# Routing tokens to experts in half tiles of 64 rows: a vision transformer layer on one core

## The chip, the cores and the metric

The kernel runs on one core of one Trainium2 chip. The metric is the device time of one execution in microseconds, as the median of several runs.

## The reference, cut to what matters

The input is 32 images of 3 x 96 x 96; patches of 16 x 16 give 36 tokens an image, 1152 in all, of width 256. After the patch embedding and a causal attention with sigmoid (16 heads of 16), each followed by what is below, a layer norm gives `xf`, and this is computed for every token:

```
scores = softmax(xf @ gate_w.T)                    # 8 experts
_, idx = top_k(scores + gate_b, 2)                 # each token takes 2
w      = take_along_axis(scores, idx)
h      = silu((xf @ w1[e] + b1[e]) * (xf @ w3[e] + b3[e]))   # 256 -> 352
y      = sum over the two e of w * (h @ w2[e] + b2[e])       # 352 -> 256
z      = the same form with shared weights sw1, sw3, sw2     # all tokens
out    = layernorm(xf + y + z)
```

## The kernel before, in words

One program per engine, each written out in order and tied to the others by semaphores. It has four parts.

1. **Embedding** (to about 26 us): the patches and the weights come in by DMA; float32 values are split into a rounded part and a rest, and TensorE multiplies in three single-pass products.
2. **Attention**, 16 pairs of images: L1164 makes the scores, L1174 transposes the values, L1189 applies them. L1164 uses 64 x 36 pieces of TensorE's array, L1189 pieces of 128 x 32, each writing its own PSUM partitions, the neighbours in turn.
3. **Routing** (`find_slots`, `positions`, `find_tokens`, `find_experts`, `find_rows` on VectorE, L974 to L1028) between the units of the shared expert (`shared_up`, `shared_gate`, `shared_down`). Each pair of token and choice gets a slot. An expert's slots begin at a multiple of 128, so that each tile of 128 slots belongs to one expert. `positions` makes, for each of 2 x 9 groups of 128 pairs, a table `at_pos` (128 x 128) that says which slot within its tile each has; `slot_tokens` (L1350) multiplies the tables on TensorE and finds, for every slot, its token. `eid` holds each tile's expert. With 2304 pairs and 8 experts, R = 25 tiles always suffice (L52), and all 25 are always computed.
4. **The routed tiles.** For tile `r` GpSimd gathers 128 rows of `h_rows` by an indirect DMA (L537), TensorE transposes them (`x_transpose`, L1227), ScalarE copies them to `xT` and a rounded `x_hi`, VectorE makes the rest `x_lo`. `up` multiplies by `w3s` in float32 (L1239) and by `w1` in six single-pass products of `x_hi`, `x_lo`, `w1_hi`, `w1_lo` (L1243 to L1249). `gate` on VectorE adds the biases from `b13` (L932) and multiplies (L942), ScalarE applies silu (L711), TensorE transposes `hid` (L1258), `down` multiplies by `w2s`, whose last row is the bias (L1271), VectorE copies the result (`keep_y`, L949) and GpSimd scatters it to `y_rows` (L545). At the end SP reads `y_rows` back and the sums and the second norm follow.

The order of the routed stage is fixed by `step` on each engine. TensorE's step `r` is `up(r)`, `x_transpose(r + 1)`, `hid_transpose(r - 1)`, `down(r - 2)`; VectorE's is `gate(r)`, with `x_lo` of `r + 1` inside, and `keep_y(r - 2)`. Steps 4 to 23 are a loop with two steps in its body on TensorE, VectorE and ScalarE. PSUM banks, `xg`, `xT`, `hid`, `hidT` and `yb` exist twice. Where an instruction needs a tile's expert, the engine first loads the number from `eid` in SBUF into a register (`value_load`: L1232 and L1262 on TensorE, L927 on VectorE).

GpSimd is in order as well: gather `r`, then scatter `r - 5`. SP's queue, after all loads, waits for the last scatter (L434).

## Time and profile before

| | us |
|---|---|
| runs of the kernel before, median (lowest to highest of 3) | 222.99 (222.53 to 223.34) |
| the profiled execution, its own time | 223.68 |
| its span (first to last instruction) | 221.9 |
| TensorE matmul busy | 207.5 (93%) |
| VectorE busy | 126.2 (57%) |
| ScalarE busy | 106.4 (48%) |
| GpSimd busy | 92.2 (42%) |
| granted TensorE clock, mean | 0.989 of full |

The span is one execution seen by the hardware profiler. Matmuls are pipelined and overlap, and a record's duration holds its way through the array too: what one costs in a row of them is the distance between starts. Stages by time: embedding to 26, attention to 66, routing and shared expert to 98, routed tiles to 197, end to 222.

### The profile page before, as it was taken

The numbers are of one execution on the slowest core, as the hardware profiler recorded it, in microseconds if no ns is written. First come the engines' busy times: TensorE is split into PE (matmuls) and PEld (weight loads), VectorE is DVE, ScalarE is ACT, GpSimd is POOL, SyncE is SP. The second block draws the span as 40 slices with busy tenths as digits, with TensorE's granted clock in tenths as the row PEclk, the third lists the DMA queues.
The fourth block names the chain that finished last, engine by engine and source line by source line (L and its number), as shares of the span: only waits on it lengthen the run. The fifth ranks groups of instructions, "written<-read, shape, count | busy, mean of one in ns | idle before, by whom it ended". The sixth has DMA issues, their size and how long they took to land.

```text
span 221.9 us, 5675 instructions
## 1 busy us (share of the span) xinstructions
PE 207.5 (93%) x1834; PEld 166.3 (75%) x1835; DVE 126.2 (57%) x366; ACT 106.4 (48%) x241; POOL 92.2 (42%) x132
## 2 busy tenths in 40 slices
PE   8889989998999999999999999999999999999770
PEld 7889866776766557776888888888888888887550
DVE  2789445454448879745464654645646556341672
ACT  5857697665562533144673443444435444321041
POOL 7700297666671000322355444554554533331061
PEclk9999999999999999999999999999999999999995
DMA  6999736565448860100122222122122221012934
GB/s 185 357 372 369 245 85 183 140 173 154 133 135 278 277 242 0 47 27 24 47 74 72 71 58 81 50 71 71 49 69 71 61 81 47 24 70 75 324 124 146
DMA packets 20103, 28.63 MB, mean 129 GB/s; under 512 B 2002, under 2 KB 16563, under 8 KB 20083
## 3 DMA queue, kind: packets, MB, share of 16 engines
q1 hardware_dynamic: 17684, 21.82, 30.4%
q0 software_dynamic: 2400, 6.56, 9.6%
q8 instruction: 12, 0.20, 0.4%
q14 instruction: 7, 0.06, 0.1%
HBM read 22.74 MB, written 5.64 MB: 128 GB/s over the span
## 4 chain that ended last, share of the span: by engine, by line
PE 68%; issue 9%; POOL 9%; DVE 7%; DMA 3%; ACT 1%; SPq 0%; DVEq 0%; POOLq 0%
PE ps_hi L1271 15%; PE ps_lo L1239 13%; PE ps_lo L1297 6%; PE ps_lo L1249 4%; PE ps_hi L1316 4%; PE ps_lo L1243 4%; PE ps_lo L1245 4%; PE ps_hi L1258 4%; POOL w_lo L517 3%; PE ps_hi L1189 3%; PE ps_lo L1164 2%; PE ps_hi L1227 2%; DMA yg<-y_rows 2%; PE ps_hi L1174 2%; PE ps_hi L1215 2%
## 5 line engine op out<-in xcount | busy, mean ns | idle before, releaser
L537 POOL DMA_INDIRECT xg<-h_rows,idx x25 | 24.4, 975 | 57.8 <-PE ps_hi L1227 36.7
L932 DVE TENSOR_TENSOR work<-ps_lo,scratch 128x352 f32<-128x352 f32 x50 | 23.9, 520 | 42.2 <-PE ps_lo L1249 42.2
L1271 PE MATMUL ps_hi<-w2s,hidT 128*128 x150 | 36.4, 380 | 0.0
L545 POOL DMA_INDIRECT y_rows<-yb,dest x25 | 24.7, 986 | 25.6 <-DVE yb L949 25.6
L1239 PE MATMUL ps_lo<-w3s,xT 128*128 x100 | 33.8, 459 | 0.4 <-ACT xT L703 0.4
L1271 PEld LDWEIGHTS ps_hi<-w2s,hidT 128*128 128x128 f32 x150 | 26.8, 191 | 2.7
L703 ACT ACTIVATE xT<-ps_hi 128x256 f32<-128x256 f32 x25 | 9.6, 382 | 36.1 <-PE ps_hi L1227 36.1
L1297 PE MATMUL ps_lo<-h1T,sw 128*128 128x384 f32 (+1 forms) x72 | 25.5, 493 | 0.3 <-DVE work L960 0.3
L598 ACT ACTIVATE scratch<-ps_lo 36x576 f32<-36x576 f32 x32 | 20.6, 645 | 10.5 <-PE ps_lo L1164 10.0
L1239 PEld LDWEIGHTS ps_lo<-w3s,xT 128*128 128x128 f32 x100 | 18.7, 189 | 7.2 <-issue 0.6
L1243 PE MATMUL ps_lo<-w_lo,x_hi 128*128 x50 | 22.8, 457 | 0.0
L711 ACT ACTIVATE work<-work 128x352 f32<-128x352 f32 x25 | 12.4, 496 | 16.1 <-DVE work L942 16.1
L1297 PEld LDWEIGHTS ps_lo<-h1T,sw 128*128 128x128 f32 (+1 forms) x72 | 12.4, 181 | 8.4 <-issue 3.0
L1245 PE MATMUL ps_lo<-w_hi,x_hi 128*128 x50 | 16.0, 321 | 0.0
L517 POOL TENSOR_TENSOR w_lo<-w1s,w_hi 128x352 fp32r<-128x352 f32 x16 | 14.5, 939 | 0.1
L827 DVE TENSOR_TENSOR scratch<-ps_hi,small_t 128x128 f32<-128x128 f32 x32 | 7.7, 282 | 10.2 <-PE ps_hi L1174 10.2
L667 ACT ACTIVATE work<-ps_lo,small_t 128x384 f32<-128x384 f32 (+1 forms) x9 | 5.2, 578 | 17.2 <-PE ps_lo L1297 17.2
L942 DVE TENSOR_TENSOR work<-work 128x352 f32<-128x352 f32 x25 | 13.0, 519 | 0.2
L949 DVE COPY yb<-ps_hi 128x256 f32<-128x256 f32 x25 | 10.5, 422 | 3.4 <-PE ps_hi L1271 3.4
L1258 PE MATMUL ps_hi<-ident,work 128*128 128x128 f32 (+1 forms) x75 | 12.3, 273 | 0.0
L1189 PE MATMUL ps_hi<-scratch 128*32 128x72 f32 x512 | 11.4, 229 | 0.8 <-ACT scratch L598 0.6
L1249 PE MATMUL ps_lo<-w_hi,x_lo 128*128 x50 | 12.2, 325 | 0.0
(187 smaller groups left out, 413.6 us busy)
## 6 DMA issues: line engine op xcount, KB each, us to landing
w1s<-in_w SPq DMA_DIRECT2D x8, 352.0 KB, 9.1
w3s<-in_w SPq DMA_DIRECT2D x8, 352.0 KB
scratch<-in_b SPq DMA_DIRECT2D x2, 1408.0 KB, 9.0
yg<-y_rows SPq DMA_DIRECT2D x9, 256.0 KB, 5.3
w2s<-in_w SPq DMA_DIRECT2D x8, 256.0 KB
wp<-in_wp_T SPq DMA_DIRECT2D x2, 864.0 KB, 8.1
wp<-in_wp_T SPq DMA_DIRECT2D x6, 272.0 KB, 4.6
h_rows<-resid SPq DMA_DIRECT2D x9, 128.0 KB, 2.1
```

The costliest lines, as they stand in the source:

```text
L517: nc.gpsimd.tensor_tensor(w1_lo[:, at], w1s[:, at], w1_hi[:, at], ALU.subtract).then_inc(w1_lo_ready, 1)
L537: nc.gpsimd.indirect_dma_start(out=xg[:, r % 2, :], out_offset=None, in_=h1_dram, in_offset=bass.IndirectOffsetOnAxis(ap=idx[:, r:r + 1], ...
L545: nc.gpsimd.indirect_dma_start(out=y_dram, out_offset=bass.IndirectOffsetOnAxis(ap=dest[:, r:r + 1], axis=0), in_=yb[:, r % 2, :], in_offs ...
L598: nc.scalar.activation(att[u][keys, :, queries].rearrange("k (p x) q -> k p x q", p=PAIRS), ps_lo[keys, PAIRS * u:PAIRS * (u + 1), 0:C * H ...
L932: v.tensor_tensor(dst, ps_lo[:, u * 2 + i, 0:HID], b13[:, bass.ds(e * H2 + i * HID, HID)], ALU.add).then_inc(done, 1)
L1239: mm(ps_lo[:, u * 2 + 1, 0:HID], xT[:, u, c * P:(c + 1) * P], w3s[:, c, bass.ds(e * HID, HID)], start=(c == 0), stop=(c == C - 1))
L1243: mm(ps_lo[:, u * 2, 0:HID], x_hi[:, u, c * P:(c + 1) * P], w1_lo[:, bass.ds(e * C * HID + c * HID, HID)], start=(c == 0), stop=False)
L1245: mm(ps_lo[:, u * 2, 0:HID], x_hi[:, u, c * P:(c + 1) * P], w1_hi[:, bass.ds(e * C * HID + c * HID, HID)], start=False, stop=False)
L1249: last = mm(ps_lo[:, u * 2, 0:HID], x_lo[:, u, c * P:(c + 1) * P], w1_hi[:, bass.ds(e * C * HID + c * HID, HID)], start=False, stop=(c == ...
L1258: last = nc.tensor.transpose(ps_hi[0:m, 1, j * P:(j + 1) * P], hid[:, u, s:s + m], ident[:, :])
L1271: last = mm(routed_y_bank(r), hidT[0:m, u, j, :], w2s[0:m, j, bass.ds(e * D, D)], start=(j == 0), stop=(j == NHC - 1))
L1297: last = mm(ps_lo[0:rows, 2 * u + j, 0:GT], sw13[:, c, at:at + rows], h1T[:, c, g * GT:(g + 1) * GT], start=(c == 0), stop=(c == C - 1))
```

## The change

An expert's slots now begin at a multiple of 64. Its full blocks of 128 lie in "pure" tiles as before. A remainder of at most 64 rows goes to half a tile; two such halves, of two experts, make a "mixed" tile, rows 0 to 63 of one, rows 64 to 127 of the other. There are R = 22 tiles, of which four, at the places 5, 9, 13 and 17 of the order, are mixed. `eid` says two experts for these, one for each half of the partitions.

- TensorE: in a mixed tile each matmul of `up` and `down` is two, for 64 output rows each, with its own expert's weights. `w1` is multiplied in float32 there (four products) and not in the six single-pass ones.
- SP loads what a mixed tile needs of the second expert, and both experts' `w1`, into `mix_w1`, `mix_w3` and `mix_w2` (room in `resid` and `h1T`). `w2` with its bias row is copied from `w2s`, which is in SBUF.
- VectorE: `gate` of a mixed tile adds the second expert's biases over all rows, waits, and then adds the first's over rows 0 to 63. `find_slots` and `find_experts` count in halves. The loop's body has four steps.
- TensorE's loop is written out.
- The nine tables `at_pos` of the second choices are made by GpSimd.

```diff
-    R = (TOP * TOK - E) // P + E
+    HALF = P // 2
+    R = -(-((TOP * TOK - E) // HALF + E) // 2)
+    MIXES = E // 2
+    PURE = R - MIXES
+    LOOP0, BODY, MIX_AT = 4, 4, 1
+    LOOP1 = LOOP0 + BODY * MIXES
+    MIX_POS = [LOOP0 + BODY * i + MIX_AT for i in range(MIXES)]
...
@@ SP, behind the loads of b13
+            sp.wait_ge(eid_ready, 1)
+            sp.wait_ge(weights_loaded, 16 * (3 * E + 1))
+            for i, n in enumerate(MIX_POS):
+                own = sp.value_load(eid[0:1, n:n + 1], min_val=0, max_val=E - 1)
+                e = sp.value_load(eid[HALF:HALF + 1, n:n + 1], min_val=0, max_val=E - 1)
+                if i:
+                    sp.wait_ge(mm1_done, MIX_POS[i - 1] + 1)
+                else:
+                    sp.wait_ge(h1_stored, 16 * NT)
+                    sp.wait_ge(y_ready, SF)
+                    sp.wait_ge(sup_done, UNITS - 1)
+                for at, w, x in ((mix_w1[:, 0], w1, own), (mix_w1[:, 1], w1, e), (mix_w3, w3, e)):
+                    sp.dma_start(at, w[bass.ds(x, 1)].rearrange("o (c p) n -> p (o c) n", p=P)).then_inc(mix_up_loaded, 16)
+                if i:
+                    sp.wait_ge(mm2_done, SF + MIX_POS[i - 1] + 1)
+                sp.dma_start(mix_w2[:, 0:NHC - 1, :], w2s[:, 0:NHC - 1, bass.ds(e * D, D)]).then_inc(mix_down_loaded, 16)
+                sp.dma_start(mix_w2[0:TAIL + 1, NHC - 1, :],
+                             w2s[0:TAIL + 1, NHC - 1, bass.ds(e * D, D)]).then_inc(mix_down_loaded, 16)
@@ GpSimd, ahead of the gathers
+            pool.wait_ge(lo_f_ready, 1)
+            for i in range(NT, TOP * NT):
+                nc.gpsimd.tensor_scalar(at_pos[:, i, :], iota_b[:, :], lo_f[:, i:i + 1], None,
+                                        ALU.is_equal).then_inc(later_pos_ready, 1)
@@ VectorE, gate
-            def gate(r, u):
+            def gate(r, u, mixed=False):
                 e = dve.value_load(eid[0:1, bass.ds(r, 1)], min_val=0, max_val=E - 1)
                 dve.wait_ge(mm1_done, r + 1)
                 if not isinstance(r, int) or r >= 1:
                     dve.wait_ge(gated_ready, r)
+                if mixed:
+                    other = dve.value_load(eid[HALF:HALF + 1, bass.ds(r, 1)], min_val=0, max_val=E - 1)
+                    for i, dst in enumerate((up1, up3)):
+                        v.tensor_tensor(dst, ps_lo[:, u * 2 + i, 0:HID], b13[:, bass.ds(other * H2 + i * HID, HID)],
+                                        ALU.add).then_inc(other_ready, 1)
+                    dve.wait_ge(other_ready, 2 * (r // BODY) if isinstance(r, int) else (r - MIX_AT) // 2)
                 for i, (dst, done) in enumerate(((up1, up1_ready), (up3, up3_ready))):
-                    v.tensor_tensor(dst, ps_lo[:, u * 2 + i, 0:HID], b13[:, bass.ds(e * H2 + i * HID, HID)],
-                                    ALU.add).then_inc(done, 1)
+                    rows = slice(0, HALF if mixed else P)
+                    v.tensor_tensor(dst[rows, :], ps_lo[rows, u * 2 + i, 0:HID],
+                                    b13[rows, bass.ds(e * H2 + i * HID, HID)], ALU.add).then_inc(done, 1)
@@ VectorE, find_slots
-                link(v.tensor_scalar(count_i[:, :], ps_hi[:, 2, NT * E:NT * E + E], float(P - 1), None, ALU.add))
-                link(v.tensor_scalar(room[:, :], count_i[:, :], -P, None, ALU.bitwise_and))
+                link(v.tensor_scalar(count_i[:, :], ps_hi[:, 2, NT * E:NT * E + E], float(HALF - 1), None, ALU.add))
+                v.tensor_scalar(room[:, 0, :], count_i[:, :], -P, None, ALU.bitwise_and)
+                link(v.tensor_scalar(room[:, 1, :], count_i[:, :], HALF, None, ALU.bitwise_and))
...
+                link(v.tensor_tensor(tend[:, :, :], sstart[:, :, :], room[:, :, :], ALU.add))
+                link(v.tensor_scalar(mixed_at[:, :], tend[:, 0, E - 1:E], float(PURE * P), None, ALU.max))
+                link(v.scalar_tensor_tensor(out=jump[:, :], in0=sstart[:, 1, :], scalar=mixed_at[:, :],
+                                            in1=tend[:, 0, :], op0=ALU.add, op1=ALU.subtract))
+                v.tensor_tensor(over[:, :, :], before_own, room[:, 0, :].unsqueeze(1).broadcast_to([P, NT, E]),
+                                ALU.is_ge)
...
+                link(v.tensor_tensor(over[:, :, :], over[:, :, :],
+                                     jump[:, :].unsqueeze(1).broadcast_to([P, NT, E]), ALU.mult))
+                link(v.tensor_tensor(place[:, :, :], place[:, :, :], over[:, :, :], ALU.add))
...
-                v.tensor_copy(lo_f[:, :], slot_lo[:, :])
+                v.tensor_copy(lo_f[:, :], slot_lo[:, :]).then_inc(lo_f_ready, 1)
...
             positions(0)
-            positions(1)
@@ TensorE, up (down likewise, in two matmuls for each of its three)
+                def halves(bank, c, own, other):
+                    for at, w in ((0, own), (HALF, other)):
+                        last = mm(ps_lo[at:at + HALF, bank, 0:HID], xT[:, u, c * P + at:c * P + at + HALF], w,
+                                  start=(c == 0), stop=(c == C - 1))
+                    return last
+
+                if mixed is not None:
+                    pe.wait_ge(mix_up_loaded, mixed * 12)
+                    for c in range(C):
+                        halves(u * 2 + 1, c, w3s[:, c, bass.ds(e * HID, HID)], mix_w3[:, c, :])
+                    for c in range(C):
+                        last = halves(u * 2, c, mix_w1[:, 0, c, :], mix_w1[:, 1, c, :])
+                    last.then_inc(mm1_done, 1)
+                    return
...
-                    if i % NT == 0:
-                        pe.wait_ge(at_pos_ready, i // NT + 1)
+                    if i == 0:
+                        pe.wait_ge(at_pos_ready, 1)
+                    elif i >= NT:
+                        pe.wait_ge(later_pos_ready, i - NT + 1)
...
-            with pe.Fori(LOOP0, LOOP1 - 1, 2) as r:
-                step(r, 0)
-                step(r + 1, 1)
...
+            for r in range(2, R):
+                step(r, r % 2, r - MIX_AT if r in MIX_POS else None, r - MIX_AT - 2 if r - 2 in MIX_POS else None)
```

## Rows read from the trace of the kernel before

**Rows 1.** Busy windows: stretch; length, busy us (count) per engine; TensorE clock, DMA share, GB/s.

```profile
10.00:26.00 16.00, 15.30 (x116) 15.09 (x115) 13.07 (x43) 10.89 (x20) 0.00 (x0) 1.00 1.04 356
...
104.00:194.00 90.00, 90.00 (x473) 76.24 (x473) 49.10 (x112) 42.04 (x124) 41.80 (x43) 1.00 0.20 61
```

**Rows 2.** Chain that ended last, in order of time: start, us, what.

```profile
108.14 1.18 PE ps_lo L1239 x4
...
109.97 0.33 PE ps_lo L1249 x2
...
110.84 1.30 PE ps_hi L1271 x6
...
112.14 1.19 PE ps_lo L1239 x4
...
192.01 1.18 PE ps_lo L1239 x4
```

**Rows 3.** Timeline, one step of the loop: start, us, engine, line, work [idle before].

```profile
114.43 0.96 DVE L932 TENSOR_TENSOR work<-ps_lo,scratch 128x352 f32<-128x352 f32 x2 [1.82 <-PE ps_lo L1249]
...
115.75 0.52 DVE L942 TENSOR_TENSOR work<-work 128x352 f32<-128x352 f32 x1
...
116.38 0.50 ACT L711 ACTIVATE work<-work 128x352 f32<-128x352 f32 x1 [0.58 <-DVE work L942]
...
117.63 0.35 PEld L1249 LDWEIGHTS ps_lo<-w_hi,x_lo 128*128 128x128 f32 x2
...
118.22 0.35 PEld L1258 LDWEIGHTS ps_hi<-ident,work 128*128 128x128 f32 x3
```

**Rows 4.** Timeline of TensorE, one pair of images in the attention.

```profile
56.26 0.66 PE L1164 MATMUL ps_lo<-scratch,hT_all 64*36 64x144 f32 x16
...
56.85 0.44 PE L1174 MATMUL ps_hi<-ident,hT_all 128*128 128x128 f32 x2
...
57.22 0.71 PE L1189 MATMUL ps_hi<-scratch 128*32 128x72 f32 x32
...
57.87 0.61 PE L1215 MATMUL ps_hi<-small_t,h1T 128*128 128x8 f32 x4
```

**Rows 5.** Register loads of VectorE (line L927): count, ns min/median/max.

```profile
L927 DVEq FUSED_REGOPS  x35: 46/190/206, 100.1 to 192.6; - x35
...
L927 DVEq TENSOR_LOAD <-eid x25: 300/306/550, 99.5 to 192.2; - x25
```

**Rows 6.** DMA issues: out<-in, queue, count, median us to landing.

```profile
xg<-h_rows,idx POOLq DMA_INDIRECT x25, 3.0
```

**Rows 7.** Timeline of VectorE: constants (first row), routing.

```profile
15.48 2.03 DVE L772 TENSOR_TENSOR first_lo<-wp,first_hi 128x864 fp32r<-128x864 f32 x2 [0.74 <-ACT first_hi L638]
...
80.00 0.17 DVE L977 TENSOR_SCALAR room<-count_i 128x8 int32<-128x8 int32 x1
...
80.72 0.23 DVE L981 TENSOR_TENSOR place<-ps_hi,sstart 128x72 f32<-128x72 f32 x1
...
83.70 0.61 DVE L960 SCALAR_TENSOR_TENSOR work<-ps_lo,small_t,work 128x384 f32<-128x384 f32 x1
...
84.23 3.01 DVE L1008 TENSOR_SCALAR scratch<-iota_b,lo_f 128x128 bf16<-128x128 bf16 x18
```

**Rows 8.** Timeline of TensorE, routing stage.

```profile
84.87 2.74 PE L1297 MATMUL ps_lo<-h1T,sw 128*128 128x384 f32 x8
...
87.45 0.82 PE L1355 MATMUL ps_hi<-scratch 128*128 128x75 bf16 x18
...
95.96 0.38 PE L1227 MATMUL ps_hi<-ident,xg 128*128 128x128 f32 x2
```

**Rows 9.** GpSimd: groups of instructions (mean ns behind the comma), then the first gather.

```profile
L517 POOL TENSOR_TENSOR w_lo<-w1s,w_hi 128x352 fp32r<-128x352 f32 x16 | 14.5, 939 | 0.1
...
L477 POOL CAST iota_b<-iota_row 128x128 bf16<-128x128 int32 x1 | 0.3, 293 | 0.0
...
90.10 1.26 POOL L537 DMA_INDIRECT xg<-h_rows,idx  x1 [20.81 <-DVE idx L1017]
```

More of the change, by code:

```diff
@@ L50, in vit_layer @@
     DT = 3
-    R = (TOP * TOK - E) // P + E
+    HALF = P // 2
[5 more added lines that the diff above has]
+    MIX_POS = [LOOP0 + BODY * i + MIX_AT for i in range(MIXES)]
+    PURE_POS = [n for n in range(R) if n not in MIX_POS]
+    SLOT = [PURE + MIX_POS.index(n) if n in MIX_POS else PURE_POS.index(n) for n in range(R)]
     MIXED = (0, 1, 4)
@@ L58, in vit_layer @@
     GT = GRP * P
+    SF = 2 * GRP
     HC = [(s, min(P, HID - s)) for s in range(0, HID, P)]
@@ L205, in vit_layer @@
         count_i = sb("count_i", [P, E], I32)
-        room = sb("room", [P, E], I32)
-        cmp_c = sb("cmp_c", [P, E, E])
-        sstart = sb("sstart", [P, E])
-        tend = sb("tend", [P, E])
+        room = sb("room", [P, 2, E], I32)
+        cmp_c = route_f(2 * E * E).rearrange("p (i e j) -> p i e j", i=2, e=E)
+        sstart = sb("sstart", [P, 2, E])
+        tend = sb("tend", [P, 2, E])
+        mixed_at = sb("mixed_at", [P, 1])
+        jump = sb("jump", [P, E])
+        over = route_f(NT * E).rearrange("p (t e) -> p t e", e=E)
         slot_f = sb("slot_f", [P, TOP, NT])
@@ L793, in _ @@
             v.tensor_scalar(own_head[:, :], iota_f[:, 0:HPP], head_f[:, :], None, ALU.is_equal)
-            v.tensor_scalar(tile_at[:, :], iota_f[:, 0:R], float(P), None, ALU.mult)
+            link(v.tensor_scalar(half_at[:, :], part[:, :], -HALF, None, ALU.bitwise_and))
+            link(v.tensor_copy(half_at_f[:, :], half_at[:, :]))
+            bodies = tile_at[:, LOOP0:LOOP1].rearrange("p (i k) -> p i k", k=BODY)
+            pure = iota_f[:, LOOP0:LOOP0 + (BODY - 1) * MIXES].rearrange("p (i k) -> p i k", k=BODY - 1)
+            for at, slots in ((tile_at[:, 0:LOOP0], iota_f[:, 0:LOOP0]),
+                              (bodies[:, :, 0:MIX_AT], pure[:, :, 0:MIX_AT]),
+                              (bodies[:, :, MIX_AT], iota_f[:, PURE:R]),
+                              (bodies[:, :, MIX_AT + 1:BODY], pure[:, :, MIX_AT:BODY - 1]),
+                              (tile_at[:, LOOP1:R], iota_f[:, LOOP1 - MIXES:PURE])):
+                v.tensor_scalar(at, slots, float(P), half_at_f[:, :], ALU.mult, ALU.add)
             for k in range(TOP):
@@ L966, in keep_shared, with step @@
                 v.tensor_tensor(acc[:, t, :], y_bank(t), resid[:, t, :], ALU.add).then_inc(y_ready, 1)
-            def step(r, u):
-                gate(r, u)
+            def step(r, u, mixed=False):
+                gate(r, u, mixed)
                 if not isinstance(r, int) or r >= 2:
@@ L1067, in _ @@
                 step(r, r % 2)
-            with dve.Fori(LOOP0, LOOP1 - 1, 2) as r:
-                step(r, 0)
-                step(r + 1, 1)
+            with dve.Fori(LOOP0, LOOP1 - BODY + 1, BODY) as r:
+                for k in range(BODY):
+                    step(r + k, k % 2, k == MIX_AT)
             for r in range(LOOP1, R):
@@ L1229, in x_transpose, with up @@
                 last.then_inc(xtr_done, 1)
-            def up(r, u):
+            def up(r, u, mixed=None):
                 e = pe.value_load(eid[0:1, bass.ds(r, 1)], min_val=0, max_val=E - 1)
@@ L1259, in hid_transpose, with down @@
                 last.then_inc(htr_done, 1)
-            def down(r, u):
+            def down(r, u, mixed=None):
                 e = pe.value_load(eid[0:1, bass.ds(r, 1)], min_val=0, max_val=E - 1)
@@ L1269, in down, with step @@
                     pe.wait_ge(y_ready, SF + r)
+                if mixed is not None:
+                    pe.wait_ge(mix_down_loaded, mixed * 8)
                 for j, m in enumerate(ROWS):
-                    last = mm(routed_y_bank(r), hidT[0:m, u, j, :], w2s[0:m, j, bass.ds(e * D, D)],
-                              start=(j == 0), stop=(j == NHC - 1))
+                    own, start, stop = w2s[0:m, j, bass.ds(e * D, D)], j == 0, j == NHC - 1
+                    if mixed is None:
+                        last = mm(routed_y_bank(r), hidT[0:m, u, j, :], own, start=start, stop=stop)
+                    else:
+                        mm(routed_y_bank(r)[0:HALF, :], hidT[0:m, u, j, 0:HALF], own, start=start, stop=stop)
+                        last = mm(routed_y_bank(r)[HALF:P, :], hidT[0:m, u, j, HALF:P], mix_w2[0:m, j, :],
+                                  start=start, stop=stop)
                 last.then_inc(mm2_done, 1)
-            def step(r, u):
-                up(r, u)
+            def step(r, u, mix_up=None, mix_down=None):
+                up(r, u, mix_up)
                 if not isinstance(r, int) or r + 1 < R:
@@ L1281, in step @@
                 if not isinstance(r, int) or r >= 2:
-                    down(r - 2, u)
+                    down(r - 2, u, mix_down)
             def shared_up(i, halves=(0, 1)):
@@ L1423, in _ @@
             hid_transpose(0, 0)
-            for r in range(2, LOOP0):
-                step(r, r % 2)
-            with pe.Fori(LOOP0, LOOP1 - 1, 2) as r:
-                step(r, 0)
-                step(r + 1, 1)
-            for r in range(LOOP1, R):
-                step(r, r % 2)
+            for r in range(2, R):
+                step(r, r % 2, r - MIX_AT if r in MIX_POS else None, r - MIX_AT - 2 if r - 2 in MIX_POS else None)
             def begin_sum(t):
```

46 lines of the change are left out of this document (28 added, 18 removed).

## The prediction

> **What bounds the kernel now.** I read the busy windows first. In the loop over the routed tiles TensorE is busy for the whole stretch at full clock, while VectorE, ScalarE and GpSimd are each under 55% [rows 1]: this stretch is TensorE's own work and nothing else. The chain of waits says the same, and it is regular: the first matmuls of a tile (`w3s`) start at 108.14 and 112.14, and the last start in that pattern is 192.01 [rows 2]. From 108.14 to 192.01 are 21 tiles: 83.87 / 21 = 3.994 us for one. Inside a step `up` takes 110.30 - 108.14 = 2.16 us, of which `w3s` is 1.18 (two float32 matmuls, four passes of 352 columns: 0.295 us a pass, 0.84 ns a column) and `w1` in its six single-pass products the remaining 0.98; `down` takes 1.30 us; the transposes lie between [rows 2].
>
> Then I asked how much slack hangs behind a step. VectorE starts its two bias additions at 114.43, multiplies at 115.75, ScalarE's silu ends at 116.38 + 0.50 = 116.88, and TensorE's transposes of `hid` want it at 118.22: 1.34 us to spare [rows 3]. `x_lo` follows the additions (0.96 us for both) at about 115.4 and is wanted at 117.63.
>
> **1. Three tiles fewer.** R falls from (2304 - 8) // 128 + 8 = 25 to ceil(((2304 - 8) // 64 + 8) / 2) = ceil(43 / 2) = 22. The program runs all R tiles whatever the data, so this can't fail to happen. 3 x 3.994 = -11.98 us. Each tile also takes a gather and a scatter with it, which were off the path.
>
> **2. Four mixed tiles (5, 9, 13, 17): TensorE.** Each `up` is now eight float32 matmuls with 64 output rows, each `down` six, alternating between output partitions 0 to 63 and 64 to 127. What a half costs depends on whether two halves run side by side. No row shows 128x64, but both neighbours stand in the attention stage. The 16 passes of L1164 (64 rows of input by 36 of output, 144 columns) would need 16 x 144 x 0.84 ns = 1.93 us one after another; from their start to the next group's are 0.59 us [rows 4]. The 32 passes of L1189 (128 by 32, 72 columns) again would need 1.93 and leave the stage after 0.65 us [rows 4]. So four tiles ran at once in both, with four different moving streams, in one bank, written in the same way (own group, next group). Two should too. Bounds for a mixed tile's matmuls against a pure one's: all halves one after another, up 16 x 0.295 = 4.72 against 2.16 and down 2.60 against 1.30, +3.9 us; full overlap, up 8 x 0.295 = 2.36 and down 1.30, +0.20 us (`w1` in float32 takes four double passes' time where the six single-pass products took 0.98). I take +0.20, being nearest to the rows.
>
> Beside that the array changes its shape. Four rounds of 0.121 us (L1164) are 0.48 of the 0.59; eight rounds of 0.060 (L1189) are 0.48 of the 0.65: 0.11 and 0.17 us are left at a change of shape, where full-size matmuls follow each other with no gap [rows 2, 4]. A mixed tile changes four times (in and out of its `up`, in and out of its `down`): 4 x 0.12 = 0.48 us. Bounds 0 (hidden by the weight load) and 4 x 0.17 = 0.68.
>
> **3. Mixed tiles: VectorE.** `gate` now waits for `mm1_done`, and only then loads the second expert's number. Such a load is 0.31 + 0.19 + 0.02 us on the queue [rows 5], exposed here, and with the gaps between these I take 0.6. Then come two additions for the other half, a wait for both, and the two of its own: +0.96 for the pair and 0.1 for the wait. Together +1.66 us before the product. Queued behind on VectorE are `x_lo` of the next tile, the product, and the copy of `yb`. The slack was 1.34, plus the 0.1 of one change of shape, so `hid` comes about 0.2 to 0.3 us late to its transposes; `x_lo` comes at the edge, 0.1 late, within the same delay. I take 0.3 a tile; bounds 0 (if the load costs nothing) and 0.6. The next `gate` starts 0.3 late and its own slack absorbs that.
>
> So a mixed tile costs 0.20 + 0.48 + 0.30 = 0.98 us more than a pure one: 4 x 0.98 = +3.9.
>
> **4. The loads on SP.** 3 x 352 KB and 352 KB of `w2s` per mixed tile. At the 356 GB/s of the embedding stage [rows 1] that is some 4 us. The first set starts once `keep_shared(5)` is done, about 99.5, and tile 5 wants it about 117; later sets have a little over three tiles, some 13 us. Cost 0. If that cover were gone, each 1 us late is 1 us per mixed tile. They share the DMA engines with the gathers, whose landing takes 3.0 us [rows 6] of the two steps (8 us) between issue and use: an extra 4 us is still covered. The engines are 20% busy in the loop [rows 1]. On SP nothing but the final reads is queued behind, which wait for the last scatter anyway.
>
> **5. Written-out TensorE tiles.** The step from 108.14 to 112.14 was written out already and took 4.00; all 21 from there, some ten of which branch back, average 3.994 [rows 2]: 0.
>
> **6. Routing.** `find_slots` gains seven small VectorE operations and one larger `cmp_c`; the neighbours from 80.00 to 80.72 are three operations, 0.24 each [rows 7]; with some not waiting for the one before, about +1.5 us; `ids` is narrower by 3/25, -0.2. So `shared_gate(4)` moves from 83.70 to about 85.0 and ends at 85.6. TensorE's `shared_up(6)` waits for it and started at 84.87 [rows 7, 8]: now about 85.65, +0.75 us. Bounds +0.4 and +1.2. The first nine tables follow on VectorE (18 took 3.01 us [rows 7]) by 87.2. The other nine are GpSimd's from about 83.9, when `lo_f` is there. No row has this operation; the cheapest neighbour is the one-input CAST of 128x128 at 0.29, the dearest the two-input subtraction of 352 columns at 0.94 [rows 9]: 2.6 to 8.4 us, so done between 86.5 and 92.3. `slot_tokens` moves to 88.2 and needs the last about 88.8. It is one-input and of 128 columns like the CAST: hidden. GpSimd then has nothing until the indices. `find_experts` grows by some 0.35 us (352 elements a partition where there were 200), and the first transposes of `xg` at 95.96 leave room: the gather is issued at 90.10 + 0.75 and lands about 94.9 against 96.7 [rows 6, 8, 9]. The new constants (some 0.8 us on VectorE) fall into the 0.74 idle ahead of L772 at 15.48 [rows 7]: 0. Total +0.75.
>
> **Sum.** The profiled execution took 223.68 us (span 221.9 and 1.8 around it). 223.68 - 11.98 + 3.9 + 0.75 = 216.35. The median of the runs is 222.99, 0.69 below the profiled one: 215.7.
>
> **Rivals.**
> - *Cheaper mixed tiles*: changes of shape hide behind weight loads and VectorE is just in time. 4 x 0.3 + 0.4: 222.99 - 11.98 + 1.6 = 212.6. For it: weight loads run ahead everywhere. Against: the gaps in the attention stage were there. 0.17.
> - *Staggered halves*: a float32 matmul is two passes; if the second pass of one half holds up the first of the next, n halves take n + 1 half-slots instead of n, up +0.3 and down +0.22 a tile: 215.7 + 2.1 = 217.8. Against it: four at once in rows 4. 0.14.
> - *Late tables*: GpSimd's nine comparisons end after 88.8. If they and VectorE's work exclude each other, 1.5 us of VectorE's tables and 2.6 of GpSimd's follow each other from 85.6 and end at 89.7, +0.9; if they cost as the 0.94 row, 92.3, +3.5. Middle +2.2: 217.9. Before the change GpSimd stood idle in that stretch, so no row shows the pair. 0.11.
> - *Halves one after another* (the other side): a matmul on 64 columns keeps its neighbour waiting because the two share the 128 input rows. 4 x (3.9 + 0.48) = 17.5, and VectorE's lateness disappears behind it: 222.99 - 11.98 + 17.5 + 0.75 = 229.3. It turns slower from 2.8 us a mixed tile. L1189 speaks against it, with the same 128 input rows. 0.08.
> - *Loads or gathers late* by 1 us or more at each mixed tile: 219.7 or above. 0.05.
>
> The Trainium skill (SBUF — State Buffer, "SBUF: two separate sides") says that a GpSimd operation and a VectorE operation in a two-port mode, or one with two SBUF inputs, take a shared port pair as an exclusive lock, the loser waiting out the whole instruction. By this rule the late-tables case is the true one with its lower price, about 216.6; by the rows of before, nothing is lost there.
>
> **How the numbers follow.** The forecast has 0.45, its own range 214 to 217.5. Range of 8 in 10: from 212.6 (the cheaper case) to 219.5 (staggered and late tables together are 219.8). Differences under 0.3% (0.7 us) can't be told from none here. Faster 0.90: all cases but the serial halves and the worst of the late loads; same 0.02; slower 0.08.
>
> **What would show it.** 22 groups of transposes of `xg`. The steps between mixed tiles stay at 3.99. In a mixed `up`, eight float32 passes' time, 2.36 us; 4.7 refutes the overlap and the forecast. Gaps of 0.1 at changes of shape. A wait of the `hid` transposes for ScalarE of 0.2 to 0.3 us in the step after a mixed one. A wait of `shared_up(6)` for VectorE of about 0.75. No wait in `slot_tokens` for GpSimd. If a mixed `up` waits for a DMA, item 4 is wrong.

## The result, and the profile after

The changed kernel takes 221.56 us (median of 7 runs, 220.85 to 222.04) against 223.07 for the kernel before on the same chip (7 runs). The ratio to it is 0.9921 with an interval of 0.9897 to 0.9944: faster by 1.5 us. The forecast was 215.7, faster by 7.3. The direction was right; the gain is a fifth of the forecast one, and 221.56 lies above the range of 212.6 to 219.5.

The profiled execution after took 221.0 us with a span of 219.3; before it was 223.68 with 221.9. I split the difference of the spans, -2.60, at the starts of each tile's first `w3s` product, which both traces have (L1239 before, L1324 or L1311 after). The first step, 2.16 us in both, is left out of the table:

| stretch | before | after | difference | forecast |
|---|---|---|---|---|
| span's start to the first `up` | 98.32 | 100.40 | +2.08 | +0.75 |
| the second step, `up(1)` to `up(2)` | 3.41 | 3.89 | +0.48 | 0 |
| `up(2)` to the last `up` | 87.95 | 83.24 | -4.71 | -11.98 + 3.9 = -8.1 |
| from there to the end | 30.05 | 29.57 | -0.5 | 0 |

Two lines of the table need care. The last one is not the change's: in the two other traces with 25 tiles (experiments 7 and 8) this stretch takes 29.3 and 29.7 us. The first line holds two things. The attention, which begins with TensorE's first matmuls of 64 rows by 36 columns, starts at 26.39 before and at 26.30 after; counted from there the line is +2.17. What lies ahead of them hangs on when VectorE's `first_lo` (L772, [rows 7]; L816 after) starts, since in all twelve traces of this case the attention begins 10.87 to 10.91 later. In the kernel before, VectorE is idle there and starts 0.13 after ScalarE's `first_hi` (ends at 15.35). In the changed kernel `first_hi` ends at 15.05, but VectorE is at its constants until 15.38, with no idle time ahead of the line:

```profile
15.41 2.03 DVE L816 TENSOR_TENSOR first_lo<-wp,first_hi 128x864 fp32r<-128x864 f32 x2
```

So the new constants cost 0.23 us here, which the weights hide by landing 0.30 earlier in this execution. In the eight other traces with the new constants the same reading gives 0.00 to 0.95.

The third line is three tiles fewer, 3 x 3.994 = -11.98, and four mixed tiles that together cost 7.28, so 1.82 each where 0.98 was forecast. Busy windows of the kernel after (columns as in [rows 1]); the second line is the step that begins with the first mixed `up` (tile 5), the third the step behind it:

```profile
104.00:194.00 90.00, 87.23 (x480) 64.67 (x479) 49.05 (x112) 39.28 (x116) 37.52 (x37) 1.00 0.37 115
118.62:123.04 4.42, 4.42 (x29) 2.80 (x29) 1.36 (x4) 1.73 (x5) 1.87 (x3) 1.00 0.30 73
123.04:127.97 4.93, 4.47 (x23) 3.36 (x22) 4.00 (x10) 2.09 (x6) 2.18 (x3) 1.00 0.74 260
```

The clock is full as before. But TensorE is no longer busy throughout [rows 1]: 2.8 of the 90 us are idle, and of the one step behind a mixed tile 0.46. There VectorE is busy for 4.00 of 4.93 us. The four steps from tile 5 take 4.42, 4.93, 4.24 and 4.19 us; a pure step takes 3.99, so together they cost +1.82. This is where the time is, seen closer. Timeline of the kernel after (start, duration, engine, line, work [idle before]):

```profile
118.62 0.51 PE L1311 MATMUL ps_lo<-w3s,xT 128*64 x1
118.62 0.51 PE L1311 MATMUL ps_lo<-h1T,xT 128*64 128x352 f32 x1
...
118.96 0.46 PE L1311 MATMUL ps_lo<-w3s,xT 128*64 x1
...
119.26 0.46 PE L1311 MATMUL ps_lo<-w3s,xT 128*64 x1
...
121.14 0.44 PE L1298 MATMUL ps_hi<-ident,xg 128*128 128x128 f32 x2
...
121.41 0.49 PE L1343 MATMUL ps_hi<-ident,work 128*128 128x128 f32 x3
...
121.74 1.46 PE L1360 MATMUL ps_hi<-w2s,hidT 128*128 x6
...
122.31 0.96 DVE L987 TENSOR_TENSOR work<-ps_lo,scratch 128x352 f32<-128x352 f32 x2 [3.06 <-issue]
...
123.41 0.95 DVE L992 TENSOR_TENSOR work<-ps_lo,scratch 64x352 f32<-64x352 f32 x2
...
124.61 0.51 DVE L1002 TENSOR_TENSOR work<-work 128x352 f32<-128x352 f32 x1
...
125.16 0.50 ACT L755 ACTIVATE work<-work 128x352 f32<-128x352 f32 x1 [2.28 <-DVE work L1002]
...
125.71 0.30 PEld L1343 LDWEIGHTS ps_hi<-ident,work 128*128 128x128 f32 x3 [0.38 <-ACT work L755]
...
126.57 1.56 PE L1360 MATMUL ps_hi<-w2s,hidT 128*128 x6 [0.31 <-issue]
...
130.76 0.43 PE L1362 MATMUL ps_hi<-w2s,hidT 128*64 x1
...
130.76 0.43 PE L1363 MATMUL ps_hi<-h1T,hidT 128*64 128x256 f32 x1
...
131.02 0.38 PE L1362 MATMUL ps_hi<-w2s,hidT 128*64 x1
```

Four readings:

- *The halves overlap fully.* Both halves of a pass start together (118.62 and 118.62; 130.76 and 130.76), and pairs follow each other every 0.295 us (118.96 to 119.26), the distance of full-width passes [rows 2]; in `down` (L1362, L1363) it is 0.216.
- *Changes of shape cost more than the gap.* From the start of the last pass before it (118.31) to the first pair (118.62) is 0.09 us more than such a pass takes (0.216), and the first pass then lasts 0.35 to its successor (118.62 to 118.96) where the next take 0.295. On the way out there are 0.095 and a first transpose of 0.165 instead of 0.108. In `down` it is 0.095 and 0.266 for 0.216 (130.76 to 131.02), and at its exit 0.09 and 0.400 for 0.295. The four add up to 0.64. The longer first pass is not a matter of shape alone: behind the late `hid`, where the shape stays, the first transpose takes 0.165 for 0.109 as well.
- *VectorE comes late to `hid`*: the transposes L1343 wait 0.38 us for silu.
- *TensorE then waits a second time*, and no engine is named: L1360 starts at 126.57, 0.86 after L1343, where one step earlier 0.33 lie between them (121.41 to 121.74). The releaser reads "issue": it was not data.

The waits of the loop name the same two places (engine, line, releaser: us in total, times, longest), beside VectorE's own, which also has "issue" as its releaser:

```profile
DVE work L987 <- issue: 12.2, 4, 3.1
...
PEld ps_hi L1360 <- issue: 2.3, 4, 0.6
...
PEld ps_hi L1343 <- ACT work L755: 1.7, 5, 0.4
```

What stands behind "issue" is on the queues. These are the register loads of the expert numbers after (count, ns min/median/max; L980 and L985 from 110 us on): VectorE's own number, the second one of a mixed tile, TensorE's for `up`, SP's:

```profile
L980 DVEq TENSOR_LOAD <-eid x19: 301/328/528, 110.7 to 189.9; - x19
L985 DVEq TENSOR_LOAD <-eid x4: 530/530/532, 121.4 to 174.7; - x4
L1303 PEldq TENSOR_LOAD <-eid x22: 298/304/862, 99.2 to 187.4; - x22
L456 SPq TENSOR_LOAD <-eid x4: 473/730/1032, 93.3 to 151.8; - x4
```

The second number takes 0.53 us where the forecast had 0.31 [rows 5]. The first instruction behind the wait starts at 121.26, the load at 121.35, and the first addition at 122.31, 1.05 us after the wait. TensorE's own load for `down` has this line (120 to 131 us):

```profile
L1347 PEldq TENSOR_LOAD <-eid x2: 299/304/308, 125.7 to 128.6; - x2
```

The first of the two stands at 125.71, right behind the late wait for `hid`, and takes 0.31; a register operation and a check of its bounds (0.15 and 0.02) follow before the matmul. Where `hid` is in time the load lies far ahead: in the kernel before it starts at 108.86 for the `down` at 110.67. L1303's 862 ns is a single load, at 105.03, in the step that takes 3.89 instead of 3.41.

In the routing stage (timeline after; [rows 7, 8] have the same places before):

```profile
83.91 6.12 POOL L592 TENSOR_SCALAR scratch<-iota_b,lo_f 128x128 bf16<-128x128 bf16 x9 [14.71 <-DVE lo_f L1060]
...
85.56 1.62 DVE L1080 TENSOR_SCALAR scratch<-iota_b,lo_f 128x128 bf16<-128x128 bf16 x9
...
85.70 2.85 PE L1389 MATMUL ps_lo<-h1T,sw 128*128 128x384 f32 x8 [0.74 <-DVE work L1020]
...
88.38 0.76 PE L1449 MATMUL ps_hi<-scratch 128*128 128x66 bf16 x16
...
89.51 0.20 PE L1449 MATMUL ps_hi<-scratch 128*128 128x66 bf16 x1 [0.37 <-POOL scratch L592]
...
90.09 0.20 PE L1449 MATMUL ps_hi<-scratch 128*128 128x66 bf16 x1 [0.38 <-POOL scratch L592]
...
90.19 2.83 PE L1408 MATMUL ps_hi<-w2s,hsT 128*128 128x256 f32 x12
```

The kernel before, behind the 18 tables that start at 87.45 [rows 8]:

```profile
88.11 2.83 PE L1316 MATMUL ps_hi<-w2s,hsT 128*128 128x256 f32 x12
```

`shared_up(6)` starts at 85.70, +0.83 on 84.87 [rows 8]. Then `slot_tokens` runs through 16 tables, and waits for GpSimd at each of the last two: from its start to the next group are 1.81 us. All 18 tables needed 0.66 before (87.45 to 88.11). That is +1.15, and with 0.83 and 0.1 of small differences it makes the +2.08. The nine tables took GpSimd 6.12 us, 0.68 each. The delay lies in GpSimd's pace, not in when it began: it started at 83.91, as forecast.

### The profile page after: what moved, and what is told of

Same layout as the page of the kernel before. It is cut to its first block and busy times, and to the rows that moved or that the text cites. A ratio compares the mean times of both kernels' runs of the same rounds, so it can differ in the third digit from the quotient of the medians.

```text
span 219.3 us, 5483 instructions
## 1 busy us (share of the span) xinstructions
PE 200.9 (92%) x1819; PEld 151.0 (69%) x1819; DVE 123.9 (57%) x363; ACT 101.5 (46%) x226; POOL 94.0 (43%) x135
## 5 line engine op out<-in xcount | busy, mean ns | idle before, releaser
L992 DVE TENSOR_TENSOR work<-ps_lo,scratch 128x352 f32<-128x352 f32 (+1 forms) x44 | 21.0, 518 | 25.7 <-PE ps_lo L1334 23.9
L584 POOL DMA_INDIRECT y_rows<-yb,dest x22 | 21.7, 987 | 31.0 <-DVE yb L1009 21.2
L1360 PE MATMUL ps_hi<-w2s,hidT 128*128 (+1 forms) x108 | 26.6, 383 | 1.3 <-issue 1.3
L1324 PE MATMUL ps_lo<-w3s,xT 128*128 x72 | 24.8, 465 | 0.9 <-ACT xT L747 0.9
L1360 PEld LDWEIGHTS ps_hi<-w2s,hidT 128*128 128x128 f32 (+1 forms) x108 | 19.3, 190 | 4.3 <-issue 2.3
L1324 PEld LDWEIGHTS ps_lo<-w3s,xT 128*128 128x128 f32 x72 | 13.1, 189 | 7.1 <-issue 2.7
L1328 PE MATMUL ps_lo<-w_lo,x_hi 128*128 x36 | 16.4, 456 | 0.0
L592 POOL TENSOR_SCALAR scratch<-iota_b,lo_f 128x128 bf16<-128x128 bf16 x9 | 6.1, 695 | 14.7 <-DVE lo_f L1060 14.7
L1343 PE MATMUL ps_hi<-ident,work 128*128 128x128 f32 (+1 forms) x66 | 11.1, 277 | 0.6 <-ACT work L755 0.2
L1330 PE MATMUL ps_lo<-w_hi,x_hi 128*128 x36 | 11.6, 322 | 0.0
L1002 DVE TENSOR_TENSOR work<-work 128x352 f32<-128x352 f32 x22 | 11.4, 519 | 0.2
```

The source lines that it names most:

```text
L584: nc.gpsimd.indirect_dma_start(out=y_dram, out_offset=bass.IndirectOffsetOnAxis(ap=dest[:, SLOT[r]:SLOT[r] + 1], axis=0), in_=yb[:, r % 2, ...
L992: v.tensor_tensor(dst[rows, :], ps_lo[rows, u * 2 + i, 0:HID], b13[rows, bass.ds(e * H2 + i * HID, HID)], ALU.add).then_inc(done, 1)
L1002: v.tensor_tensor(gated[:, u, :], up1, up3, ALU.mult).then_inc(gated_ready, 1)
L1324: mm(ps_lo[:, u * 2 + 1, 0:HID], xT[:, u, c * P:(c + 1) * P], w3s[:, c, bass.ds(e * HID, HID)], start=(c == 0), stop=(c == C - 1))
L1328: mm(ps_lo[:, u * 2, 0:HID], x_hi[:, u, c * P:(c + 1) * P], w1_lo[:, bass.ds(e * C * HID + c * HID, HID)], start=(c == 0), stop=False)
L1330: mm(ps_lo[:, u * 2, 0:HID], x_hi[:, u, c * P:(c + 1) * P], w1_hi[:, bass.ds(e * C * HID + c * HID, HID)], start=False, stop=False)
```

## The experiments

Each edit is to the changed kernel unless it says otherwise. Ratios are to the kernel before, which was run beside each and stood at 223.05 to 223.09; the changed kernel itself was not run again, and its 221.56 is the median of the result.

**1. Is it the second number's load behind the wait?** It moves ahead of it:

```
 e = dve.value_load(eid[0:1, ...])
+if mixed: other = dve.value_load(eid[HALF:HALF+1, ...])
 dve.wait_ge(mm1_done, r + 1)
 ...
-    other = dve.value_load(eid[HALF:HALF+1, ...])
```

> The changed kernel with one edit: in a mixed tile's gate VectorE loads the second expert's number right after the first, before it waits for TensorE, instead of behind that wait. Theory: in the changed kernel the step after a mixed up is 4.93 us against 3.99 because hid is late by some 0.4 us and TensorE's sequencer then has to make its own register load in the open; the exposed load on VectorE (0.53 + 0.19 and gaps, 1.05 us from the wait's end to the first addition) causes it. Without it hid is in time: that step falls to 4.1, the mixed tile's excess from 1.80 to about 0.86 us, the median from 221.6 to 217.8. Rival: the two more additions (0.96 us) are the cause and the load only a part; then the step falls to 4.5 at most and the median to 219.8.

Measured: 217.50 us, ratio 0.9746 (0.9714 to 0.9777), 4.1 us less than the changed kernel. The timeline of this kernel at the same tile:

```profile
121.54 0.95 DVE L988 TENSOR_TENSOR work<-ps_lo,scratch 128x352 f32<-128x352 f32 x2 [2.12 <-PE ps_lo L1312]
...
123.84 0.51 DVE L1003 TENSOR_TENSOR work<-work 128x352 f32<-128x352 f32 x1
...
124.38 0.50 ACT L755 ACTIVATE work<-work 128x352 f32<-128x352 f32 x1 [1.33 <-DVE work L1003]
...
125.47 0.34 PEld L1344 LDWEIGHTS ps_hi<-ident,work 128*128 128x128 f32 x3
```

The additions now wait for TensorE's L1312, silu ends at 124.88, and the transposes wait for nothing. The step takes 4.01 us (4.01, 3.99 and 3.99 behind the other three mixed tiles) instead of 4.93 to 4.96: with the lateness gone, both of TensorE's waits are gone. The two added additions alone do not make `hid` late.

**2. How much of it is TensorE's own number?** VectorE stays late; TensorE loads `down`'s number before the wait for `hid`:

```
+e = pe.value_load(eid[0:1, bass.ds(r - 2, 1)])
 hid_transpose(r - 1, 1 - u)
-down(r - 2, u, mix_down)        # loads it itself, here
+down(r - 2, u, mix_down, e)
```

> The changed kernel with one edit: TensorE loads the expert's number for down ahead of its wait for hid, not behind it. Theory: of the 0.94 us that the step after a mixed up is longer, 0.48 is TensorE's own register load, which the sequencer can only begin once the wait for hid is over; with the load ahead of the wait these 0.48 go at each of four mixed tiles, median 221.6 - 2.0 = 219.6, while the wait for hid itself stays at 0.3 to 0.4. Rival: the gap in front of down is the wait for hidT from ScalarE, so the edit changes nothing, 221.6.

Measured: 218.99 us, ratio 0.9831 (0.9796 to 0.9867). Timeline of this kernel:

```profile
125.92 0.30 PEld L1343 LDWEIGHTS ps_hi<-ident,work 128*128 128x128 f32 x3 [0.38 <-ACT work L755]
...
126.31 1.46 PE L1361 MATMUL ps_hi<-w2s,hidT 128*128 x6
```

The transposes are as late as before (0.38), but `down` follows after 0.39. The step takes 4.35 instead of 4.93 to 4.96. So of the 0.95 us that the step loses, 0.60 is TensorE's own load (0.48 was expected), and 0.36 is `hid` coming late.

**3. All 18 tables back on VectorE.**

```
-for i in range(NT, TOP * NT):            # GpSimd's nine
+for i in range(TOP * NT, TOP * NT):      # none
-for i in range(k * NT, (k + 1) * NT):    # VectorE
+for i in range(TOP * NT):
```

> The changed kernel with one edit undone: VectorE makes all 18 position tables, GpSimd none. Theory: GpSimd's nine comparisons take 6.1 us and hold slot_tokens by 1.15 us; VectorE's nine more take 1.5 us and are ready 0.2 to 0.3 us after TensorE is there. slot_tokens loses about 0.9 us, median 220.7. Rival: shared_gate(5), weigh and keep_shared(0), which stand behind the tables on VectorE, come 1.5 us later and hold something else: no gain, 221.6 or above.

Measured: 219.81 us, ratio 0.9856 (0.9831 to 0.9882). In its timeline `slot_tokens` is one group again:

```profile
85.97 3.01 DVE L1080 TENSOR_SCALAR scratch<-iota_b,lo_f 128x128 bf16<-128x128 bf16 x18
...
89.13 0.73 PE L1449 MATMUL ps_hi<-scratch 128*128 128x66 bf16 x18 [0.17 <-DVE scratch L1080]
...
89.70 2.84 PE L1408 MATMUL ps_hi<-w2s,hsT 128*128 128x256 f32 x12
```

From its start to the next group are 0.57 instead of 1.81. In this execution everything from the embedding on lies 0.41 later, since the new constants hold `first_lo` by 0.94 and not by 0.23, and still the first `up` is 0.49 earlier (99.91): 0.90 gained. The medians differ by 1.75, more than this; the profiled executions by 0.6. I rest only the 0.90 on it.

**4. What do the mixed tiles cost in all?** They run like pure ones, and SP loads nothing for them. This leaves out the second expert's products and biases in four tiles.

> The changed kernel with the four mixed tiles computed as pure ones on TensorE and VectorE (one expert for all 128 rows) and without SP's loads for them: left out are the second expert's products and biases. It prices three tiles fewer by themselves. Theory: all steps 3.99, 7.2 us less than the changed kernel in the routed stage, and 0.5 less in step 1, whose register load of TensorE took 0.86 us while SP's first loads ran: median 213.9. Rival: fewer tiles are not worth 3.99 us each, because something else (gathers, scatters, the end) takes over: 217 or above.

Measured: 214.26 us, ratio 0.9608 (0.9583 to 0.9633). Every step from `up(3)` on is 3.99 to 4.01, and the second one 3.41. So all that the mixed tiles bring, their loads included, is 7.3 us (the stretches say 7.28 + 0.48); the rest of the change gives 8.8, which is the 11.98 less 3.1 us. Of these the routing stage takes 2.15: the first `up` starts at 101.07 here and at 98.32 before, with the attention beginning 0.60 later in this execution, 0.41 of it because of the new constants. The rest of the 3.1, some 0.6, is not placed.

**5. Do SP's loads cost something?** Mixed shapes and additions stay; all that SP does for them (its transfers, and its own register loads of the two numbers) and TensorE's waits for it are gone, so the second expert's weights are left out.

> The changed kernel without SP's loads for the mixed tiles and without TensorE's waits for them: left out are the weights of the second expert, whose places hold other data; all matmuls run. Theory: in the changed kernel register loads are slow where these transfers run beside them: TensorE's at 105.03 took 0.86 us, VectorE's in the mixed gate 0.53 each time against 0.30 elsewhere, because mm1_done of the mixed tile also starts the next set. Without them step 1 falls from 3.89 to 3.4, VectorE's load to 0.30 and the step after a mixed up from 4.93 to 4.7: median 221.6 - 0.5 - 0.9 = 220.2. Rival: the second number is slow because it stands in partition 64, and step 1 is long for another reason: 221.6.

Measured: 220.45 us, ratio 0.9893 (0.9856 to 0.9929). Register loads of this kernel (VectorE's second number, then TensorE's for `up`):

```profile
L965 DVEq TENSOR_LOAD <-eid x4: 526/531/532, 120.6 to 173.9; - x4
```

```profile
L1283 PEldq TENSOR_LOAD <-eid x22: 299/302/495, 98.9 to 186.6; - x22
```

The 862 ns are gone and the second step is 3.41 again: the +0.48 came with SP's work, whose first set is issued from 101.06 to 104.8 in the changed kernel and lands up to 108.3 and later. The step follows the load in the other traces too: with a load of 0.72, 0.74, 0.76, 0.80, 0.82 and 0.86 us (experiments 3, 1, 9, 6, 2 and the changed kernel) it takes 3.75, 3.77, 3.78, 3.82, 3.84 and 3.89. What in SP's work makes the load slow isn't separated. It isn't any transfer: the second set of `w1` and `w3`, issued from 121.41, lands up to 126.96, and beside it TensorE's loads at 125.71 and 126.87 took 0.31 and 0.30. The slower ones beside later sets (0.50, 0.47 and 0.47 at 134.06, 151.87 and 169.66) stand beside the copies out of `w2s`, and SP reads a register itself at 104.85, 134.02 and 151.83, but not at 169.66, where the copies run alone.

But the second number still takes 0.53, and the step behind a mixed tile is still 4.92 to 4.96. That half of the theory fell.

**6. Why 0.53?** Experiment 1 with VectorE's own number read from partition 64 too, so that it never changes the partition. This leaves out the first expert's bias in the mixed tiles.

> The kernel of e1 (second number loaded ahead of the wait) with VectorE's own number read from partition 64 as well, so that all its register loads read one partition; left out is the first expert's bias in mixed tiles. Theory: the 0.53 us of the second load and of the one behind it are the price of going to another partition; now all take 0.30. Time as e1, 217.5, since the loads are covered. Rival: a load in a mixed gate is slow for another reason (SP's transfers starting): still 0.53.

Measured: 217.38 us in one run. Register loads of experiment 1, then of this kernel:

```profile
L982 DVEq TENSOR_LOAD <-eid x4: 523/526/526, 119.8 to 170.6; - x4
```

```profile
L982 DVEq TENSOR_LOAD <-eid x4: 302/340/390, 119.4 to 170.5; - x4
```

In experiment 1 the load behind each of these, which goes back to partition 0, takes 0.526 or 0.527 as well; here it takes 0.302 to 0.305. So a load of VectorE takes 0.53 when it reads from another partition than its load before; with SP's work gone (experiment 5) it took 0.53 as well. The time is experiment 1's, since the loads lie ahead of the wait there.

**7. Written-out tiles alone.** The kernel before, with TensorE's loop over the tiles written out (`for r in range(2, R)`) and nothing else.

> The kernel before with one part of the change alone: TensorE's 25 tiles written out, no loop. Theory: nothing, 223.1, all steps 3.99. Rival: the branch back costs a fetch of instructions now and then, or the longer program costs more of them: 0.5 us or more either way.

Measured: 222.66 us, ratio 0.9991 (0.9971 to 1.0011): no difference, and the steps are 3.99 to 4.00 as before.

**8. GpSimd's tables alone.** The kernel before, with the nine second-choice tables on GpSimd as in the change.

> The kernel before with one part of the change alone: GpSimd makes the nine tables of the second choices. Theory: GpSimd starts at 82.4 and needs 0.68 us each, so the last is ready at 88.5, where TensorE wants it at 88.1: slot_tokens 0.5 us longer, median 223.6. The tables behind VectorE's idle time take 0.58, those beside its work 0.60 to 0.87. Rival: the 0.68 came from SBUF traffic of the changed kernel's find_slots alone; with 0.3 each nothing is late: 223.1.

Measured: 223.66 us, ratio 1.0030 (1.0001 to 1.0059), slower by 0.6 us, which the runs alone barely tell from nothing. The timeline is plain, though: TensorE waits for the last table, and from the start of `slot_tokens` to the next group are 1.41 us (87.04 to 88.45) instead of 0.66, +0.75.

```profile
82.03 6.27 POOL L555 TENSOR_SCALAR scratch<-iota_b,lo_f 128x128 bf16<-128x128 bf16 x9 [13.16 <-DVE lo_f L996]
...
87.04 0.94 PE L1363 MATMUL ps_hi<-scratch 128*128 128x75 bf16 x17
...
88.35 0.21 PE L1363 MATMUL ps_hi<-scratch 128*128 128x75 bf16 x1 [0.37 <-POOL scratch L555]
```

This part of the change costs by itself, and the same mechanism shows in both kernels.

**9. Does the order of the halves matter?** The four products of one half first, then the four of the other, instead of in turn.

> The changed kernel with the order of a mixed up turned: both matmuls of the own half, then both of the other, for w3 and then for w1, where the changed kernel alternates. Theory: halves run side by side only if neighbours in the order go to different partitions; two in a row to the same half wait for each other, and TensorE takes matmuls in order. A mixed up is then 13 to 14 passes of 0.295 us, 4.0 in place of 2.36, at four tiles +6 to +7 us: about 228. Rival: each half has its own queue deep enough, the order is free: 221.6, up 2.4.

Measured: 221.24 us in one run, span 219.5; the step with the mixed `up` takes 4.47 instead of 4.42. Its timeline of TensorE in the first mixed `up`:

```profile
118.75 0.51 PE L1311 MATMUL ps_lo<-w3s,xT 128*64 x1
118.76 0.51 PE L1311 MATMUL ps_lo<-h1T,xT 128*64 128x352 f32 x1
119.09 0.46 PE L1311 MATMUL ps_lo<-w3s,xT 128*64 x1
119.11 0.46 PE L1311 MATMUL ps_lo<-h1T,xT 128*64 128x352 f32 x1
```

Both halves run side by side although the program writes one behind the other. The other half's first matmul (`h1T`, 118.76) starts ahead of the own half's second, which the program puts before it. The theory fell; the overlap doesn't depend on neighbours in the program.

**10. The repairs together**: the number's load ahead of the wait; the second expert's additions on rows 64 to 127 only and with no wait behind them; TensorE's number early; all tables on VectorE; `shared_gate(4)` ahead of the wide comparisons of `find_slots`; `slot_tokens` behind `shared_down(2)`; SP's first set behind the third tile's `up`.

> The changed kernel with its losses repaired: the second number loaded ahead of the wait; the second expert's biases added over rows 64 to 127 only, without a wait in between; TensorE's number for down loaded ahead of its wait for hid; all 18 tables on VectorE; shared_gate(4) ahead of the wide comparisons, slot_tokens behind shared_down(2), find_rows behind keep_shared(4); SP's first set behind the third tile. Theory: -3.8 for the late hid, -2.0 for the stalls of shared_up(6) and slot_tokens, -0.5 for step 1: 221.6 - 6.3 = 215.3. Rival: the reordering only moves the wait, the gather then lands late for the first transposes: 216.8, as with the first four edits.

Measured: 214.37 us (214.25 to 214.41), ratio 0.9611 (0.9579 to 0.9644). Windows of this kernel in the loop, and its register loads (VectorE, then TensorE's early one):

```profile
104.00:190.00 86.00, 86.00 (x481) 65.42 (x481) 48.34 (x110) 38.38 (x114) 37.60 (x39) 1.00 0.40 126
```

```profile
L981 DVEq TENSOR_LOAD <-eid x22: 301/318/1534, 99.3 to 183.5; - x22
```

```profile
L1377 PEldq TENSOR_LOAD <-eid x20: 296/302/1401, 104.7 to 183.3; - x20
```

TensorE is busy throughout again. The first `up` starts at 98.17, which is 0.15 before that of the kernel before, and a mixed tile costs 4.42 + 3.99 + 4.23 + 4.19 - 15.98 = 0.85. The two loads of 1.53 and 1.40 us stand at 112.2, where SP's first set of transfers now is; that step, the one ahead of the first mixed tile, takes 4.21 where it is 4.10 in the changed kernel, so moving the set made its cost smaller (0.1 for 0.48) and not nothing. The seven edits were run together; what each of the last ones gives alone is not shown. This kernel is faster than both, by 8.7 and 7.2 us.

## Why the prediction was wrong, by its own steps

The sum was 223.68 - 11.98 + 3.9 + 0.75 = 216.35; the profiled execution took 221.0. The difference of 4.7 us is 3.4 in the mixed tiles, 1.3 ahead of the first `up`, 0.5 in the second step, less 0.5 at the end.

**Item 1, three tiles fewer: right.** There are 22 tiles, and the undisturbed steps take 3.99.

**Item 2, TensorE in a mixed tile: mechanism right, one term too small.** The overlap that I read from the two attention groups [rows 4] holds, and experiment 9 shows it independent of order; with it `up` and `down` cost the forecast +0.20. The four changes of shape measured 0.64 for the forecast 0.48, within its upper bound of 0.68: beside the gap the first pass in the new shape is longer by 0.05 to 0.10. The Trainium skill (TensorEngine Tiling (Array Packing), "Key Properties") says that changing the tiling mode drains the array; the trace agrees, with 0.09 us more between the starts at each of the four changes. Both together are 0.84, and experiments 1 and 10 leave 0.85 to 0.87 for a mixed tile whose `hid` is in time.

**Item 3, VectorE in a mixed tile: the step that failed.** It forecast 0.3 us a tile; measured are 0.95, and 4 x 0.65 = 2.6 us is over half of the whole miss; without it the median would have been some 219.0, inside the range. The path on VectorE was the right one: the second number exposed behind the wait, the slack used up, `hid` late by 0.36 (experiment 2) for "0.2 to 0.3". That this number fits is in part luck, as two of its terms were off in opposite directions. The exposed load costs 0.94 and not 0.6 (against experiment 1, both counted from the tile's first matmul), since the load is 0.53 and not 0.31. The additions bring silu only 0.89 later and not 1.06 (from the first addition to silu's end are 3.34 in experiment 1 and 2.45 in [rows 3]). What the step left out is the other engine. It named what is queued behind the wait on VectorE, and not what is queued behind TensorE's wait for `hid`. That is a register load, which in a pure tile runs while the array is busy with matmuls already queued. Once TensorE's sequencer really stands in the wait, the load comes after it, with the array empty: 0.60 us (experiment 2). The trace of the kernel before shows this once, and it was overlooked: in its second step TensorE's load (L1232) starts together with the `hid` transposes at 102.95, and the next matmul follows only at 103.89, with 0.64 us idle ahead of its weight load put down to "issue". The lateness and this load are not independent: experiment 1 takes away the first and both go.

**Item 4, SP's loads at 0: wrong by 0.5.** The weights came in time: no `up` waits for a DMA. SP's work disturbs something that was not on the list: register loads of the sequencers. One of TensorE's took 0.86 instead of 0.30 while the first set was running, in the one stretch in which the next `up` hangs directly on it. Experiment 5 removes it with all of SP's work.

**Item 5, written-out tiles at 0: right** (experiment 7).

**Item 6, routing: one part right, two wrong.** `shared_up(6)` was forecast at +0.75 and measured +0.83. GpSimd's tables were taken as hidden, from a price of 0.29 each, the lower one of two neighbours [rows 9]. They take 0.60 (one starts each 0.58) even where VectorE is idle, the last three in the changed kernel and in experiment 8, and 0.63 to 0.96 beside VectorE's work. The sum of 6.12 us lies within the bounds of 2.6 to 8.4, but the slack, from 83.91 to some 89.0, allowed only 0.57 each. Taking the lower end was the mistake: a comparison with a scalar per partition is not a cast. So the late-tables rival happened with +1.15, near the lower end of its +0.9 to +3.5; taking the tables back gains 0.9 (experiment 3), and moving them alone costs 0.75 (experiment 8). The new constants, a third term of this item, stood at 0 because of 0.74 us of idle time in one trace. They take 0.96 more (11.66 to 15.38 against 11.99 to 14.75), and the idle time goes with the landing of the weights: in experiment 7, where the constants are the old ones, it is 0.23.

At 0.58 each, nine tables would have ended at 89.1 and cost some 0.2, by my estimate; the other 0.9 us is what they lost beside VectorE. The first two took 0.87 and 0.79 from start to start, and beside them ran VectorE's L1061 and L1064, each with two inputs from SBUF.

The Trainium skill (SBUF — State Buffer, "SBUF: two separate sides") says that a GpSimd operation and a VectorE operation in a two-port mode, or one with two SBUF inputs, lock a shared pair of ports for a whole instruction, and the other waits. The trace agrees in part. GpSimd's first two tables are longer by 0.29 and 0.21 than the undisturbed 0.58, a little less than the 0.37 and 0.34 us for which L1061 and L1064 were still running. The other way round nothing is held up: L1064 started at 84.55, with GpSimd's first table running to 84.77, and took 0.56 as in experiment 3, where GpSimd has no tables. VectorE's own nine tables took 1.53 us to its next operation; in experiment 3 its 18 take 2.92, so 1.46 for nine.

**The chances.** 0.45 stood on the forecast and 0.11 on the late tables. What happened lay outside all cases, because several terms missed at once and nearly all in one direction. The one case whose time would have fitted, loads or gathers late (219.7 or above, 0.05), did not happen. Three costs stood at zero, as hidden or unseen: TensorE's load (4 x 0.60), SP's work (0.48) and GpSimd's tables (1.15), beside the 0.23 of the constants. The three are 4.0 us together, and only the last had a rival with its mechanism.

What stays open: what in SP's work makes a register load slow (the traces show when, not where it waits), and how much of the difference of the medians in experiment 3 beyond 0.9 us is real.

## What to carry to other kernels

When a change makes one engine late, follow the lateness into the waiting engine's instruction queue: everything behind the wait that was hidden only because the sequencer ran ahead, register loads above all, is then paid as well. Load a register ahead of the wait where its value is there already; here that one line gave 4 of the 7 us that the change had left lying. For an operation that no row shows, don't let the cheapest neighbour decide that it is hidden, and let a cost set to zero carry its uncovered price into the range.

## What the runs showed of the hardware

- A register load from SBUF takes 0.30 us by the median (0.30 to 0.55 in the kernel before), on VectorE 0.53 when its load before read another partition (experiments 5 and 6), and 0.86 to 1.53 in single cases beside SP's first set (the changed kernel, experiment 10).
- Two 64-column halves of the array run float32 matmuls side by side at the full rate of each, even when the program writes all of one half first (experiment 9). In these traces a change of shape costs 0.15 to 0.20 us in all, gap and longer first pass.
- A GpSimd comparison of 128x128 bf16 with a scalar per partition takes 0.60 us alone (one starts each 0.58) and up to 0.96 beside VectorE; VectorE starts one each 0.16.
